# Value copies, PSUM operands, a stage seam and a prefix sum in a two-layer transformer kernel

**Profiler page.** How to read it: one execution, slowest core, us unless ns; L and a number is a source line. 1 busy time by engine, 2 the same in 40 slices (tenths; PEclk the granted TensorE clock), 3 DMA queues, 4 the chain that set the end, 5 groups by cost and what they waited for, 6 DMA issues and landing times. The chain is left out here.

```text
span 2677.8 us, 36563 instructions
## 1 busy us (share of the span) xinstructions
PE 2288.7 (85%) x11902; PEld 1540.1 (58%) x11902; DVE 1438.3 (54%) x3488; ACT 1026.0 (38%) x2481; POOL 976.1 (36%) x931
## 2 busy tenths in 40 slices
PE   6999989989955999982988956999998998996997
PEld 3555533336843666661555633655657777775876
DVE  3544577853365888876888527566522222242325
ACT  3333344431212566653454334445432333332330
POOL 3544434414574555541655531121200000028144
PEclk9999999989977999995988978999999999978999
DMA  5200000012981000001000000100001000014454
GB/s 209 102 0 0 1 0 0 1 78 74 294 261 39 1 0 0 0 1 59 16 16 9 8 18 16 32 17 24 36 1 72 0 0 0 0 36 146 129 173 146
DMA packets 85445, 134.99 MB, mean 50 GB/s; under 512 B 9169, under 2 KB 70866, under 8 KB 84178
## 3 DMA queue, kind: packets, MB, share of 16 engines
q1 hardware_dynamic: 73042, 99.99, 11.4%
q0 software_dynamic: 12288, 33.57, 4.0%
HBM read 76.77 MB, written 56.75 MB: 50 GB/s over the span
## 5 line engine op out<-in xcount | busy, mean ns | idle before, releaser
L2734 PEld LDWEIGHTS ps<-sb 128*128 128x128 f32 x1536 | 186.4, 191 | 54.6 <-DVE sb L2792 43.4
L2734 PE MATMUL ps<-sb 128*128 128x64 f32 x1536 | 191.8, 275 | 25.9 <-DVE sb L2792 24.1
L350 POOL TENSOR_TENSOR sb<-sb 128x512 f32<-128x512 f32 x128 | 128.9, 1042 | 164.1 <-ACT sb L622 141.8
L2706 POOL COPY sb<-sb 128x512 f32 x16 | 9.8, 610 | 362.6 <-DVE sb L2792 362.6
L1675 POOL TENSOR_TENSOR sb<-sb 128x512 f32<-128x512 f32 x128 | 129.4, 1042 | 4.2 <-ACT sb L1798 4.2
L2045 PE MATMUL ps<-sb 128*128 128x512 f32 x256 | 123.6, 639 | 3.5 <-DVE sb L2217 3.5
L2718 PE MATMUL ps<-sb 128*128 (+1 forms) x408 | 121.5, 404 | 2.4 <-PEq L2689 2.4
L2437 PE MATMUL ps<-sb 128*128 128x256 f32 x512 | 113.6, 381 | 6.2 <-ACT sb L2482 6.2
L2432 PE MATMUL ps<-sb 128*128 128x512 f32 x256 | 115.3, 605 | 3.5 <-ACT sb L2477 1.9
L2333 POOL TENSOR_TENSOR sb<-sb 128x1024 f32<-128x1024 f32 x8 | 18.8, 2349 | 257.7 <-ACT sb L2454 257.7
L2054 PE MATMUL ps<-sb 128*128 128x256 f32 x512 | 111.9, 379 | 0.8 <-ACT sb L2096 0.8
(11 more groups left out here) (432 smaller groups left out, 5641.0 us busy)
## 6 DMA issues: line engine op xcount, KB each, us to landing
sb<-xs SPq DMA_DIRECT2D x80, 256.0 KB, 3.7
ys<-sb SPq DMA_DIRECT2D x80, 256.0 KB, 2.6
xs<-sb SPq DMA_DIRECT2D x20, 512.0 KB, 15.3
sb<-gates SPq DMA_DIRECT2D x32, 256.0 KB, 4.8
sb<-w_exp SPq DMA_DIRECT2D x1, 4616.0 KB, 15.5
sb<-x SPq DMA_DIRECT2D x8, 512.0 KB, 3.8
xr<-sb SPq DMA_DIRECT2D x32, 128.0 KB, 3.0
sb<-xr SPq DMA_DIRECT2D x8, 512.0 KB, 4.4
```

Source lines behind the costliest of these rows:

```text
L350: ins = pool.tensor_tensor(self.kb[j % 2][:, m, b, :, :], bc(keys(m, b), 1, HH), bc(const(self.core, "head"), 2, NS), ALU.mult)
L2734: ins = pe.matmul(gate(i, n)[:, m, :], W[n][:, KD + k, m * P:(m + 1) * P], x[:, k, :], start=False, stop=(k == KD - 1), skip_group_check=True)
```

**Starting point.**

| | before |
|---|---|
| median of 3 runs | 2677.88 us |
| the profiled execution's own time | 2679.82 us |
| its span in the profile | 2677.8 us |
| TensorE (PE) busy | 2288.7 us, 85% |
| VectorE (DVE) busy | 1438.3 us, 54% |
| ScalarE (ACT) busy | 1026.0 us, 38% |
| GpSimd (POOL) busy | 976.1 us, 36% |
| mean granted TensorE clock | 0.937 |

**Reference program.**

```python
D, H, FF = (256, 16, 1024)
def logmap0(x):
    n = _norm(x)
    return jnp.arctanh(jnp.clip(n, EPS, MAX_TANH_ARG)) * x / n
def expmap0(v):
    n = _norm(v)
    return jnp.tanh(n) * v / n
def mobius_add(x, y):
    x2, y2, xy = jnp.sum(x * x, -1, keepdims=True), jnp.sum(y * y, -1, keepdims=True), jnp.sum(x * y, -1, keepdims=True)
    num = (1 + 2 * xy + y2) * x + (1 - x2) * y
    den = (1 + 2 * xy + x2 * y2).clip(EPS)
    return num / den
def plin(x, w, b):
    return expmap0(logmap0(x) @ w + b)
...
# _L1_cond_ref: tile attention (stage 4), then feed-forward (stage 5)
residual = x
xm = expmap0(layer_norm(logmap0(x)) * (1 + sc_msa) + sh_msa)
q, k, v = (_to_heads(plin(xm, w, b)) for w, b in ((w_q, b_q), (w_k, b_k), (w_v, b_v)))
scores = jnp.einsum('bhqd,bhkd->bhqk', logmap0(q), logmap0(k)) / math.sqrt(HD)
attn = jax.nn.softmax(scores, axis=-1)
out_h = expmap0(jnp.einsum('bhqk,bhkd->bhqd', attn, logmap0(v)))
attn_t = g_msa * logmap0(plin(_from_heads(out_h), w_o, b_o))
x = mobius_add(residual, expmap0(attn_t))
residual = x
xm = expmap0(layer_norm(logmap0(x)) * (1 + sc_mlp) + sh_mlp)
ff_t = g_mlp * logmap0(plin(plin(xm, w_f1, b_f1), w_f2, b_f2))
x = mobius_add(residual, expmap0(ff_t))
# _L1_attn_ref (stage 6) begins
x2 = _layernorm(x, g1, be1)
...
# _L1_ffn_ref (stage 8): each token goes to two of eight experts
logits = jnp.einsum('btd,ed->bte', x, gate_w)
_, idx = jax.lax.top_k(logits + lb_bias, K)
```

**Change tried.**

- Stage 4: the two matmuls that copied each tile's values to both partition halves, and the two VectorE products that masked them, go. The value blocks are zeroed once; then ScalarE copies the two quarters that stay in their half and VectorE writes the two that cross, with the scaling, from SBUF.
- Stage 5: a part of the operands of the addition's small VectorE steps, the bias row and the first result of the modulation lie in PSUM. The order of steps within a turn changes: TensorE transposes group t+1 after the fourth block of group t and not after the first, ScalarE and VectorE take the addition's steps earlier.
- Stages 5 and 6: the last turns of stage 5 also carry the addition for stage 6's group 0 up to its normalised rows, and the first half of that for group 1; stage 6 starts without them.
- Stage 8: TensorE's prefix sums of the first wave are issued ahead of the second wave's logits.

```diff
--- before.py
+++ after.py
+    APART, CELLS = 1, 6
...
+        self.nvp, self.szp, self.q = self.nv, self.sz, h.work[9][:, sl]
+        if self.apart:
+            cell = lambda i: core.bank(bank)[:, TILES * i:TILES * (i + 1)]
+            self.kk, self.den, self.tmp, self.nvp, self.szp, self.q = (cell(i) for i in range(self.CELLS))
...
         self.g["m1"].mark(dve.tensor_scalar(self.sz, self.zn2, TINY, None, ALU.max), self.t)
         dve.wait_ge(*self.g["m2"].done(self.t, 2))
-        L(dve.tensor_scalar(self.sz, self.sz, 1.0, None, ALU.min))
-        L(dve.tensor_tensor(self.nv, self.vn2, self.sz, ALU.mult))
-        L(dve.tensor_tensor(self.nv, self.nv, self.sz, ALU.mult))
+        L(dve.tensor_scalar(self.szp, self.sz, 1.0, None, ALU.min))
+        L(dve.tensor_tensor(self.nv, self.vn2, self.szp, ALU.mult))
+        L(dve.tensor_tensor(self.nv, self.nv, self.szp, ALU.mult))
+        L(dve.tensor_scalar(self.q, self.nv, TINY, None, ALU.max))
         self.g["m1"].mark(dve.tensor_scalar(self.nv, self.nv, TINY, None, ALU.max), self.t)
-        L(dve.tensor_tensor(self.xv, self.xv, self.sz, ALU.mult))
+        L(dve.tensor_tensor(self.xv, self.xv, self.szp, ALU.mult))
 
     def dve_factors(self, dve, last):
         L = self.L(dve)
-        nv, e, kk, tmp, a1, A, B, den = self.nv, self.e, self.kk, self.tmp, self.a1, self.A, self.B, self.den
+        nv, e, kk, kn, tmp, a1, A, B, den, q = self.nv, self.e, self.kk, self.kn, self.tmp, self.a1, self.A, self.B, self.den, self.q
         dve.wait_ge(*self.g["m2"].done(self.t, 5))
-
-        L(dve.scalar_tensor_tensor(tmp, e, 1.0, nv, ALU.add, ALU.mult))
+        if self.apart:
+            L(dve.tensor_copy(self.nvp, nv))
+
...
+        blank = core.at(w_v2, 4 * 544)
+
+        def quarter(values, rows, b, a):
+
+            half, src = slice(NS * a, NS * a + NS), slice(NS * b, NS * b + NS)
+            v = rows[src, 2 * D:3 * D].rearrange("p (h a d) -> p h a d", h=HEADS // 2, a=2)[:, :, a, :]
+            return values[b][half, :, a, 0:HD], v
+
+        def factor(b, a):
+
+            return bc(hsc[NS * b:NS * b + NS, 2 * HEADS:3 * HEADS].rearrange("p (h a) -> p h a", a=2)[:, :, a], 2, HD)
 
...
+                core.blank(pool, pool.memset(blank, 0.0))
...
-                        before(pe, "values", n)
+                        before(pe, "qkT", n)
...
-                    n = N[3]
-                    if n is not None:
-                        pe.wait_ge(*g["qkT"].done(n, 1))
-                        for b in range(BT):
-                            ins = pe.matmul(core.bank(5)[:, b * D:(b + 1) * D], const(core, "dup")[:, b * P:(b + 1) * P], sc[(i - 3) % 2][:, 2 * D:3 * D],
-                                            start=True, stop=True)
-                        ins.then_inc(g["vdup"].sem, 1)
...
-                        pe.wait_ge(*g["values"].done(n, 1))
+                        pe.wait_ge(*g["vsame"].done(n, 1))
+                        pe.wait_ge(*g["vother"].done(n, 1))
...
+                    n = N[3]
+                    if n is not None:
+                        act.wait_ge(*g["scd"].done(n, 1))
+                        before(act, "heads", n, 3)
+                        for b in range(BT):
+                            ins = act.activation(*quarter(v2[(i - 3) % 4], sc[(i - 3) % 2], b, b), ACT.Copy)
+                        g["vsame"].mark(ins, n)
...
-                    n = N[3]
-                    if n is not None:
-                        dve.wait_ge(*g["vdup"].done(n, 1))
-                        before(dve, "heads", n, 3)
-                        for b in range(BT):
-                            src = core.bank(5)[:, b * D:(b + 1) * D].rearrange("p (a b c) -> p a b c", a=HEADS // 2, b=2)
-                            ins = dve.tensor_tensor(v2[(i - 3) % 4][b][:, :, :, 0:HD], src, half, ALU.mult)
-                        g["values"].mark(ins, n)
                     n = N[0]
...
+                    n = N[2]
+                    if n is not None:
+                        dve.wait_ge(*g["hfac"].done(n, 2))
+                        before(dve, "heads", n, 3)
+                        for b in range(BT):
+                            ins = dve.tensor_tensor(*quarter(v2[(i - 2) % 4], raw[(i - 2) % 2], b, 1 - b), factor(b, 1 - b), ALU.mult)
+                        g["vother"].mark(ins, n)
...
-        b_o = core.at(HROWS + 3 * D, D)
+        b_o, b_row = core.bank(3)[:, 2 * P:2 * P + D], core.at(HROWS + 3 * D, D)
...
-        mob = [MobiusChain(core, g, h, t) for t in range(GROUPS)]
+        mob = [MobiusChain(core, g, h, t % GROUPS, 3, t) for t in range(GROUPS + 2)]
+        N1, N2 = GROUPS, GROUPS + 1
...
-                gated(0)
-                dot(0)
-                gated(1)
-                dot(1)
+                for a in range(3):
+                    gated(a)
+                    dot(a)
                 for t in range(GROUPS):
-                    a = some(t + 2)
-                    if a is not None:
-                        gated(a)
-                        dot(a)
                     for m in range(KF):
                         square(t, m)
+                    if t + 3 <= N2:
+                        gated(t + 3)
+                        dot(t + 3)
...
-                        if m == 0 and n is not None:
+                        if m == 3 and n is not None:
                             turn(n)
...
                     pe.wait_ge(*g["f1q"].done(t, 1))
-                    if t:
+                    if n is not None:
+                        pe.wait_ge(*g["sb1"].done(n, 1))
+                    else:
                         pe.wait_ge(*g["fnk"].done(t - 1, 1))
                     for j in range(TILES):
-                        ins = pe.matmul(core.bank(3)[:, j:j + 1], sqf[0][:, j * P:(j + 1) * P], ones[:, 0:1], start=True, stop=True)
+                        ins = pe.matmul(core.bank(2)[:, j:j + 1], sqf[0][:, j * P:(j + 1) * P], ones[:, 0:1], start=True, stop=True)
...
                 for t in range(GROUPS):
-                    n, a, f = some(t + 1), some(t + 2), some(t + 3)
+                    n, a, f = some(t + 1), upto(t + 2, N1), upto(t + 3, N2)
                     if t:
                         act.wait_ge(*g["fn"].done(t - 1, 1))
                     f1(t, 0)
+                    if a is not None:
+                        vlengths(a)
                     f1(t, 1)
                     if a is not None:
-                        vlengths(a)
+                        mob[a].act_second(act)
                     f1(t, 2)
-                    f1(t, 3)
-                    if n is not None:
-                        square(n)
-                    f1(t, 4)
-                    if a is not None:
-                        mob[a].act_second(act)
-                    f1(t, 5)
                     if a is not None:
                         mob[a].act_length(act)
+                    f1(t, 3)
+                    if f is not None:
+                        first(f)
+                    f1(t, 4)
+                    if f is not None:
+                        zlengths(f)
+                    f1(t, 5)
+                    if n is not None:
+                        square(n)
                     f1(t, 6)
                     f1(t, 7)
+                    if a is not None:
+                        residual(a)
                     if n is not None:
                         factor(n)
                     f2(t, 0)
-                    if a is not None:
-                        residual(a)
                     f2(t, 1)
-                    if a is not None:
+                    if a == N1:
+                        spread()
+                    elif a is not None:
                         nrm[a].act_lengths(act)
                         nrm[a].act_angles(act)
                     f2(t, 2)
-                    if a is not None:
+                    if a is not None and a != N1:
                         nrm[a].act_spread(act)
-                    if f is not None:
-                        first(f)
                     f2(t, 3)
-                    if f is not None:
-                        zlengths(f)
...
                 def first(a):
+                    if a >= GROUPS:
+                        dve.wait_ge(*g["fnk"].done(a - GROUPS, 1))
+                        dve.wait_ge(*g["zc"].done(a - GROUPS, TILES))
                     mob[a].dve_first(dve)
                     for j in range(TILES):
-                        z = XM[:, a * TILES + j, :]
-                        g["zdone"].mark(dve.scalar_tensor_tensor(z, z, mob[a].s2[:, j:j + 1], b_o, ALU.mult, ALU.add), a)
+                        z = XM[:, a * TILES + j, :] if a < GROUPS else Z[:, (a - GROUPS) * TILES + j, :]
+                        g["zdone"].mark(dve.scalar_tensor_tensor(z, z, mob[a].s2[:, j:j + 1], b_o if a < GROUPS else b_f2, ALU.mult, ALU.add), a)
...
+                def normed_next():
+                    dve.wait_ge(*g["lnext"].done(0, 2))
+                    for j in range(TILES):
```

(119 more changed lines are left out.)

56 lines of the change are left out of this document (28 added, 28 removed).

**Forecast.** TensorE was taken to set the tile and feed-forward turns. Gains of 22 (tile attention), 44 (feed-forward), 25 (seam) and 3 us (prefix sums) sum to 94 us, so 2584 us, between 2555 and 2625; faster by over 0.5%: 0.93.

**After the run.** Change in run time: -2.8%.

The changed kernel takes 2602.98 us in the median of four runs (2598.15 to 2607.92), the kernel before 2677.61 us beside it. The ratio is 0.9719, with a 95% interval of 0.9701 to 0.9737: 75 us, 2.8% faster. The forecast was 2584 us, in a range of 2555 to 2625.

What follows compares the result with a forecast made beforehand.

Steps and rivals of the forecast that it cites:

- Feed-forward turns: Stage 5: PSUM operands and later transposes leave TensorE alone to set the turn, about 5.5 us x 7 = 38 us.
- 6 us in the start: Stage 5, feed-forward: 6 us saved in its start, besides the 38 us from seven turns.
- the sum of 44: Stage 5, feed-forward: 38 us from seven turns and 6 us in the start.
- Tile attention, 22 us: Stage 4: TensorE sets the turn; deleting two matmuls saves 0.75 us x 32 = 24 us, less 2 us for the memset.
- The 2 us that the forecast took off for the memset: Stage 4, tile attention: the new memset costs 2 us, taken off the 24 us saved.
- The seam, 25 us: Stage 5 to 6: first rows made in the last feed-forward turns; of TensorE's 30.34 us wait some 5 us remain.
- danger: Last feed-forward turns: extra chain lengthens them by what the seam saves; part of the about 2700 us case (slower: 0.04).
- Prefix sums, 3 us: Last stage: the reordered prefix sums give perhaps 3 us.

**Why the prediction came near in time although three of its four terms were off.**

The forecast was 94 us: 22 in the tile attention, 44 in the feed-forward, 25 at the seam between the feed-forward and the next stage, 3 in the last stage's prefix sums. The measured gain is 75 us. Its main cause is in the feed-forward: most of VectorE's steps there no longer wait for GpSimd, because one of their operands lies in PSUM. With only these operands put back into SBUF the kernel takes 2656.6 us: its ratio to the kernel before is 0.9901 and not 0.9719, so 49 of the 75 us are gone. The last stage's prefix sums put back alone cost 11 us, the seam put back alone 12 us, the tile attention put back alone 5 us. Together these are 77 us; as each figure is uncertain by 6 to 8 us, that shows only that no large part is missing. Point by point:

- **Feed-forward turns: right in mechanism, 38 us forecast for seven turns.** TensorE alone was to set the turn, 5.5 us less in each. The first turn that has the new form takes 31.1 us instead of 39.9, and the three that follow 32.5 to 32.8 instead of about 39; turns 1 to 6, counted from 0, save 33 us together, and 44 without the next stage's extra steps. A four-column step that took 1.10 us beside GpSimd takes 0.16 or 0.17 with a PSUM operand, and the four steps with the bias row 1.66 us, where they take 4.54 with the row in SBUF. The turns fell further than forecast because TensorE's own work in a turn shrank too, from 33.7 to about 31.2 us: its granted clock rose from 0.91 to 1.00, as its long pause went.
- **"6 us in the start": wrong.** The way to the first block got 3 us shorter, but the first turn, 46.7 us before, took 51.2 us. TensorE waits there in three places, for 2.4 to 4.7 us each, instead of once for 12.2 us; the sum of the waits hardly changes, but its own work takes 39.8 us instead of 34.5, with the granted clock between 0.50 and 0.95 in the pieces between the waits. That the new order of group 1's steps causes this was not tested. The stage as a whole saved 31 us, or 42 without the next stage's extra steps, so the sum of 44 was nearly right with its two parts off.
- **Tile attention, 22 us: the step that failed.** The forecast took the busiest engine for the only limit: TensorE was busy for 42.04 of 44.10 us, so its deleted 0.97 us a turn were to come back nearly whole. Behind TensorE's 11.03 us stood a closed loop of waits through three engines, with turns of 10.4 to 11.4 us: ScalarE stores a projection and squares the next, VectorE sums the squares, ScalarE takes logarithms and copies probabilities, TensorE transposes and multiplies them. The turn went from 11.10 to 10.83 us only. Putting the tile attention's old form back cost 5 us, no more than the noise; the stage by itself takes 437 to 439 us with the new form and 441 and 444 with the old one. Leaving out the new copies, and with them the values, gave 8 us, and moving one 0.84 us step on ScalarE out of the loop gave 15 us, with turns of 10.40 us. That is less than the 11.03 us that TensorE needed with the deleted matmuls, so their value was there, but behind a loop that no share of busy time shows; the moved step together with the old form was not tried. The 2 us that the forecast took off for the memset were about right: the stage's first matmul waits 1.3 to 1.9 us longer in the kernels that have it.
- **Why the loop has long and short turns.** VectorE's step on 51 columns, with input and output in SBUF, takes 0.2 us in two turns of every four and 0.9 to 1.0 us in the other two (in one of four before the change, 1.09 us). The turns are 10.4 us long in the first case and 11.1 to 11.4 in the second. GpSimd works through four products of 1.04 us at that moment in every turn, so it is not whether a product runs that differs, but where in a product the step begins. It ends about 0.1 us after the next product has started: it took 1.01 us when it began 0.08 us after a product's start (1008.49 us), and 0.20 when it began 0.11 us ahead of the next one (1031.13 us). No run changed this step alone. A short case, with GpSimd's four products:

```profile
1030.13 4.04 POOL L1704 TENSOR_TENSOR sb<-sb 128x512 f32<-128x512 f32 x4
1031.02 0.20 DVE L1909 TENSOR_SCALAR sb<-sb 128x51 f32<-128x51 f32 x1
```

- **The seam, 25 us: right at the seam, not in the sum.** TensorE's pause fell from 30.3 to 3.4 us, the 5 us of start-up that the forecast left being 3.4. But the sum let the extra steps run for nothing in the last turns, though the forecast named their cost as a danger; they cost 7.5 and 3.8 us there. By the trace a part of it is the next stage's bias row, which stayed in SBUF: the four steps with it take 5.34 us, with the other row in PSUM 1.66. No run moved that row. Net, 12 us by the times with the seam put back.
- **Prefix sums, 3 us: mis-sized, 11 us.** The forecast gave the 3 us without working them out. The second wave's logits, which stood ahead of the sums, are 64 matmuls of 8 columns that take 11.2 us, at a mean granted clock of 0.63; the scan of the first wave's sums stood idle for 11.09 us behind them, in the trace of the kernel before too, and nothing later in the stage took that time back.

So the near hit is in part luck. By the kernels with one part put back, the tile attention and the seam gave 30 us less than forecast, and the prefix sums and the feed-forward's operands 13 us more.

The Trainium skill, "SBUF — State Buffer", section "Who interferes with whom", says that a VectorE instruction with two SBUF inputs contends with a GpSimd instruction that reads SBUF, and that one with at most one SBUF input, outside the modes that use two ports, does not. The traces agree: the same four-column steps (L1196, L1198) take 0.16 and 0.17 us with one operand in PSUM and 0.89 and 1.12 with both in SBUF, in two kernels that differ only in where the feed-forward's operands lie. By the same section of the Trainium skill `tensor_scalar` can enter a mode that uses both ports and contend with a single input. The 51-column step, which has one input and takes 0.20 or 1.01 us by when GpSimd's next product starts, agrees too.

**What to carry to other kernels.**

Where VectorE works in a chain of small steps beside a busy GpSimd, look at the operands: giving each two-operand step one operand in PSUM was worth 49 us here, more than any reordering. The steps that keep both operands in SBUF gain nothing, and one that moves into GpSimd's working time gets slower: the residual's four additions went from 1.67 to 6.28 us. Before counting on matmuls taken off a TensorE that is busy for 95% of a turn, walk the turn's waits from engine to engine until they close; if the loop is nearly as long as the turn, cut the loop too, by moving a step into an engine's pause. Before a wait that costs little work, look in the engine's queue for a long piece of work ahead of it that nobody waits for yet.

**What the runs showed of the hardware.**

- Beside a steadily working GpSimd, chained four-column steps of VectorE with SBUF operands do not all stretch: mostly every second one takes 0.9 to 1.1 us, about one GpSimd instruction (1.04 to 1.27 us), and the one between 0.16 us. Beside GpSimd instructions of 2.35 us, in the kernel with the operands back in SBUF, the held-up steps take 2.2 to 2.3 us.
- 64 matmuls of 128x128 weights by 8 columns took 11.1 us in the kernel before, although TensorE was never idle in them: the granted clock was 1.00 in the first 2.5 us, fell while they ran, and was 0.50, the level of 1.2 GHz, in the last 5.4 us (mean 0.63). The same 64 took 8.99 us in the changed kernel, where the clock stayed at 0.97 to 1.00 for the first 5.3 us and was 0.50 in the last 3.5 (mean 0.79).
